# Attention values: one fp32 product against two fp32r products with GpSimd splitting and summing the probabilities

### Which function is being tuned?

```python
rw = _gating(hidden_states, sim_matrix, gates)
q = jnp.einsum('bte,bted->btd', rw, jnp.einsum('btc,ecd->bted', hidden_states, q_proj))
k = jnp.einsum('bte,bted->btd', rw, jnp.einsum('btc,ecd->bted', hidden_states, k_proj))
v = jnp.einsum('bte,bted->btd', rw, jnp.einsum('btc,ecd->bted', hidden_states, v_proj))
scores = jnp.einsum('bqd,bkd->bqk', q, k) * scale          # head dimension 64
scores = jnp.where(causal, scores, -jnp.inf)
attn = jnp.einsum('bqk,bkd->bqd', jax.nn.softmax(scores, axis=-1), v)
mixed = attn[:, :, None, :] * rw[..., None]
return jnp.einsum('bted,edc->btc', mixed, o_proj)
```

### What was edited?

The value product becomes two fp32r products. ScalarE takes the exponential twice from the same scores, once rounded to fp32r (`p_h`) and once in fp32 (`p_t`); GpSimd subtracts them (`p_l`). The values are kept rounded beside their remainders, as 128 columns (`v_two`), split by GpSimd during the projections. The first product takes all 128 columns with `p_h`, the second the 64 rounded columns with `p_l`. The column of ones is gone: GpSimd adds up the probabilities of a chunk in `p_sum`, and TensorE sums that over the partitions. The result lies in two halves, which ScalarE and VectorE copy and add in place of ScalarE's three copies. The value product alternates between banks 4 and 1, the small transposes share bank 0 alone, and the order constants differ.

```diff
@@ -86,10 +85,10 @@
     return REP[s] * CHUNKS, REP[s] * TILES
 
 
-PE_COST = {"prep": 0.9, "low": 0.0, "max": 0.23, "nm": 0.22, "st": 0.46, "pv": 0.86, "sum": 0.9, "rw": 0.9, "bc": 0.0, "og": 0.87}
-PV_LAG = 2
-BC_AHEAD = 2
-OUT_FROM = 1.1
+PE_COST = {"prep": 0.9, "low": 0.0, "max": 0.23, "nm": 0.22, "st": 0.46, "pv": 0.46, "sum": 0.9, "rw": 0.9, "bc": 0.0, "og": 0.87}
+PV_LAG = 3
+OUT_FROM = 2.6
+BC_AHEAD = 2.4
 PREP_AT = 1.2
 PREP_ROW_END = 12.7
 LOW_FROM = 3.9
...
@@ -119,11 +118,13 @@
 
 def outputs(c):
 
-    events = []
-    for g in range(E // 2 + BC_AHEAD):
-        events += [("bc", c, g)] if g < E // 2 else []
-        events += [("og", c, g - BC_AHEAD)] if g >= BC_AHEAD else []
+    events = [("og", c, g) for g in range(E // 2)]
     return events[:-2] + [("sum", c, 0)] + events[-2:]
+
+
+def with_spreads(placed):
+
+    return placed + [(at - BC_AHEAD, ("bc", *e[1:])) for at, e in placed if e[0] == "og"]
 
 
 def maxima(c):
...
@@ -141,7 +142,7 @@
         main, out, late = attention(c), outputs(c - 1) if c else [], [] if last else maxima(c + 1)
         total = sum(PE_COST[e[0]] for e in main + out + late) + 2.0
         row_end = (c + 1) % PER_ROW == 0
-        placed = spaced(main, 0.0, total) + spaced(out, OUT_FROM, total) + [(0.0, ("rw", c, 0))]
+        placed = spaced(main, 0.0, total) + with_spreads(spaced(out, OUT_FROM, total)) + [(0.0, ("rw", c, 0))]
         if not last:
             after_prep = PREP_ROW_END if row_end else PREP_AT
             start = after_prep + MAX_FROM if c else 0.0
...
@@ -169,7 +171,8 @@
 
 
 SHARED = [e for e in ORDER if e[0] in ("nm", "sum", "rw")]
-SHARED_BANKS = (0, 1)
+SHARED_BANKS = (0,)
+VALUE_BANKS = (4, 1)
 
 
 def prep_bank(c):
...
@@ -186,9 +189,11 @@
     return SHARED[n] if n >= 0 else (None, 0, 0)
 
 
-PT_RING = 4
+PT_RING = 3
+HI_RING = 5
+LO_RING = 3
 PARTS = 4
-ATT = 3
+ATT = 2
 SLOTS = 8
 LOWS = 2
 
...
@@ -327,20 +332,24 @@
-        qkv = sb("qkv", [P, TILES, VONE])
+        qkv = sb("qkv", [P, TILES, QKV])
+        v_two = sb("v_two", [P, TILES, 2 * HD], F32R)
+        p_sum = sb("p_sum", [P, 2, CHUNK])
+        p_h = sb("p_h", [P, HI_RING, CHUNK], F32R)
+        p_l = sb("p_l", [P, LO_RING, CHUNK], F32R)
-        sum_s = sb("sum_s", [HD + 1, 2, CHUNK])
+        small = sb("small", [P, 2, CHUNK])
+        rw_t, att_h = small[0:E, :, :], small[HD:P, :, :]
-        rw_t = sb("rw_t", [E, 2, CHUNK])

...
@@ -480,7 +489,7 @@
                     normalised(s, par, par)
 
                 pool.wait_ge(sem("xn_ready", s), after(C0 + 1))
-                for tile, value in ((k_one[HD:HD + CT, :].bitcast(F32), 1.0), (qkv[:, :, QKV:VONE], 1.0)):
+                for tile, value in ((k_one[HD:HD + CT, :].bitcast(F32), 1.0),):
                     own.did(nc.gpsimd.memset(tile, value))
                     own.settle()
 
...
@@ -497,17 +506,51 @@
                     nc.gpsimd.tensor_tensor(qkv[:, bass.ds(n, 1), 0:QKV].rearrange("p o d -> p (o d)"), prod[:, q, 2, :], prod[:, q, 3, :],
                                             ALU.add).then_inc(sem("qkv_done", s), 1)
 
+                def split(c):
+
+                    tiles = slice(CT * c, CT * (c + 1))
+                    pool.wait_ge(sem("qkv_done", s), after(N0 + CT * (c + 1) - 1))
+                    own.did(nc.gpsimd.tensor_copy(v_two[:, tiles, 0:HD], qkv[:, tiles, 2 * HD:QKV]))
+                    own.settle()
+                    nc.gpsimd.tensor_tensor(v_two[:, tiles, HD:2 * HD], qkv[:, tiles, 2 * HD:QKV], v_two[:, tiles, 0:HD].bitcast(F32),
+                                            ALU.subtract).then_inc(sem("v_split", s), 1)
+
                 def chunk(c, par, ahead):
                     for t in range(CT):
                         gather(c, par, t)
                         if ahead and t == 1:
                             normalised(s, c + 2, par)
+                        if c and t == 1:
+                            split(c - 1)
 
                 for i in range(0, CHUNKS // 2 - 1):
                     for par in range(2):
                         chunk(2 * i + par, par, True)
                 for par in range(2):
                     chunk(CHUNKS - 2 + par, par, False)
+                split(CHUNKS - 1)
+
+                def remainder(c, k):
+
+                    n = nth(s, ("st", c, k))
+                    pool.wait_ge(sem("exp_done", s), n)
+                    if n > LO_RING:
+                        pool.wait_ge(sem("pv_done", s), n - LO_RING)
+                    cols = slice(max(k - CT * (c % PER_ROW), 0) * P, CHUNK)
+                    nc.gpsimd.tensor_tensor(p_l[:, PLACE["st", c, k] % LO_RING, cols], p_t[:, PLACE["st", c, k] % PT_RING, cols],
+                                            p_h[:, PLACE["st", c, k] % HI_RING, cols].bitcast(F32), ALU.subtract).then_inc(sem("p_low", s), 1)
+                    if k == 0:
+                        if C0 + c > 1:
+                            pool.wait_ge(sem("sum_done", s), C0 + c - 1)
+                        nc.gpsimd.tensor_copy(p_sum[:, c % 2, :], p_t[:, PLACE["st", c, k] % PT_RING, :]).then_inc(sem("p_added", s), 1)
+                    else:
+                        pool.wait_ge(sem("p_added", s), n - 1)
+                        nc.gpsimd.tensor_tensor(p_sum[:, c % 2, cols], p_sum[:, c % 2, cols], p_t[:, PLACE["st", c, k] % PT_RING, cols],
+                                                ALU.add).then_inc(sem("p_added", s), 1)
+
+                for kind, c, k in ORDER:
+                    if kind == "st":
+                        remainder(c, k)
 
             def heads(s):
 
...
@@ -813,21 +856,25 @@
 
                 def values(c, k):
 
-                    pe.wait_ge(sem("exp_done", s), nth(s, ("st", c, k)))
-                    if k == 0 and C0 + c:
-                        pe.wait_ge(sem("att_ready", s), ATT * (C0 + c))
+                    pe.wait_ge(sem("p_low", s), nth(s, ("st", c, k)))
+                    if k % CT == 0:
+                        pe.wait_ge(sem("v_split", s), C0 + PER_ROW * (c // PER_ROW) + k // CT + 1)
+                    if k == 0 and C0 + c > 1:
+                        pe.wait_ge(sem("att_ready", s), ATT * (C0 + c - 1))
                     cols = slice(max(k - CT * (c % PER_ROW), 0) * P, CHUNK)
-                    nc.tensor.matmul(bank(4)[0:HD + 1, cols], qkv[:, ROW_TILES * (c // PER_ROW) + k, 2 * HD:QKV + 1],
-                                     p_t[:, PLACE["pv", c, k] % PT_RING, cols], start=(k == 0), stop=(k == key_tiles(c) - 1),
+                    tile, dst = ROW_TILES * (c // PER_ROW) + k, bank(VALUE_BANKS[c % 2])
+                    high, low = p_h[:, PLACE["st", c, k] % HI_RING, cols], p_l[:, PLACE["st", c, k] % LO_RING, cols]
+                    nc.tensor.matmul(dst[:, cols], v_two[:, tile, :], high, start=(k == 0), stop=False, skip_group_check=True)
+                    nc.tensor.matmul(dst[0:HD, cols], v_two[:, tile, 0:HD], low, start=False, stop=(k == key_tiles(c) - 1),
                                      skip_group_check=True).then_inc(sem("pv_done", s), 1)
 
                 def sums(c, n):
 
-                    pe.wait_ge(sem("att_ready", s), ATT * (C0 + c + 1))
+                    pe.wait_ge(sem("p_added", s), nth(s, ("st", c, key_tiles(c) - 1)))
                     shared_left(("sum", c, n))
                     for t in range(CT):
-                        last = nc.tensor.matmul(bank(shared_bank(("sum", c, n)))[:, t:t + 1], sum_s[HD:HD + 1, c % 2, t * P:(t + 1) * P],
-                                                ones[HD:HD + 1, 0:1], start=True, stop=True)
+                        last = nc.tensor.matmul(bank(shared_bank(("sum", c, n)))[:, t:t + 1], p_sum[:, c % 2, t * P:(t + 1) * P],
+                                                one_col, start=True, stop=True)
                     last.then_inc(sem("sum_done", s), 1)
 
                 def weights(c, n):
...
@@ -1156,9 +1203,12 @@
                 def probabilities(c, k):
 
                     act.wait_ge(sem("st_done", s), nth(s, ("st", c, k)))
+                    if nth(s, ("st", c, k)) > HI_RING:
+                        act.wait_ge(sem("pv_done", s), nth(s, ("st", c, k)) - HI_RING)
+                    cols = slice(max(k - CT * (c % PER_ROW), 0) * P, CHUNK)
+                    nc.scalar.activation(p_h[:, PLACE["st", c, k] % HI_RING, cols], bank(6 + PLACE["st", c, k] % 2)[:, cols], ACT.Exp, scale=HD ** -0.5)
                     if nth(s, ("st", c, k)) > PT_RING:
-                        act.wait_ge(sem("pv_done", s), nth(s, ("st", c, k)) - PT_RING)
-                    cols = slice(max(k - CT * (c % PER_ROW), 0) * P, CHUNK)
+                        act.wait_ge(sem("p_added", s), nth(s, ("st", c, k)) - PT_RING)
                     nc.scalar.activation(p_t[:, PLACE["st", c, k] % PT_RING, cols], bank(6 + PLACE["st", c, k] % 2)[:, cols], ACT.Exp,
                                          scale=HD ** -0.5).then_inc(sem("exp_done", s), 1)
 
...
@@ -1166,10 +1216,8 @@
 
```

(23 more changed lines are left out.)

### What did one profiled run look like?

How to read it: one execution, slowest core, us unless ns; L and a number is a source line. 1 busy time by engine, 2 the same in 40 slices (tenths; PEclk the granted TensorE clock), 3 DMA queues, 4 the chain that set the end, 5 groups by cost and what they waited for, 6 DMA issues and landing times.

```text
span 1127.8 us, 15323 instructions
## 1 busy us (share of the span) xinstructions
PE 940.0 (83%) x5062; PEld 742.8 (66%) x5062; DVE 765.6 (68%) x2145; ACT 491.5 (44%) x1060; POOL 336.6 (30%) x358
## 2 busy tenths in 40 slices
PE   1828763738799999899989987979999999999994
PEld 1526532525589999766566655769999856666664
DVE  4476749576778989766366715769898966456623
ACT  2436573426544555533434235535554543333330
POOL 1525550325656766400000002137676500000000
PEclk9968876868989999899999998989999989999998
DMA  6000000000000000042232220000000032223223
GB/s 209 1 0 1 1 1 0 1 0 1 0 1 1 1 1 1 3 143 70 72 96 85 71 72 1 1 1 2 1 1 2 1 119 82 67 85 97 71 72 94
DMA packets 27326, 43.06 MB, mean 38 GB/s; under 512 B 4976, under 2 KB 9072, under 8 KB 26992
## 3 DMA queue, kind: packets, MB, share of 16 engines
q1 hardware_dynamic: 27248, 42.09, 11.9%
HBM read 39.45 MB, written 2.62 MB: 37 GB/s over the span
## 4 chain that ended last, share of the span: by engine, by line
PE 70%; DVE 16%; issue 7%; ACT 5%; POOL 1%; DMA 0%; DVEq 0%; ACTq 0%
PE PS L729 22%; PE PS L847 11%; PE PS L820 10%; PE PS L784 3%; PE PS L808 2%; PE PS L809 2%; PE PS L624 2%; PE PS L711 2%; PE PS L654 2%; DVE X L1666 2%; PE PS L829 1%; PE PS L575 1%; DVE xn L1347 1%; PE PS L580 1%; PE PS L639 1%
## 5 line engine op out<-in xcount | busy, mean ns | idle before, releaser
L1121 ACT ACTIVATE prod<-PS,gate_s 128x192 f32<-128x192 f32 x384 | 140.5, 418 | 124.9 <-PE PS L729 120.4
L1590 DVE SCALAR_TENSOR_TENSOR acc<-PS,gate_s,acc 128x192 f32<-128x192 f32 x512 | 188.0, 406 | 7.1 <-PE PS L729 5.5
L729 PE MATMUL PS<-wqkv_h,xt_h 128*128 128x384 f32 x512 | 181.3, 354 | 2.1 <-ACT prod L1121 2.0
L729 PE MATMUL PS<-wqkv_l,xt_h 128*128 128x384 f32 x512 | 174.0, 340 | 0.0
L729 PE MATMUL PS<-wqkv_h,xt_l 128*128 128x384 f32 x512 | 174.0, 340 | 0.0
L1162 ACT ACTIVATE p_t<-PS 128x512 f32<-128x512 f32 (+3 forms) x160 | 83.7, 531 | 184.2 <-PE PS L811 110.7
L847 PEld LDWEIGHTS PS<-late,mx_s 128*128 128x128 f32 x1024 | 131.5, 195 | 49.0 <-issue 23.5
L847 PE MATMUL PS<-late,mx_s 128*128 128x128 f32 x1024 | 139.1, 282 | 20.9 <-DVE mx_s L1658 14.3
L820 PE MATMUL PS<-p_t,qkv 128*65 128x512 f32 (+3 forms) x320 | 143.6, 534 | 0.0
L1626 DVE TENSOR_REDUCE row_max<-PS 128x1 f32<-128x512 f32 (+3 forms) x160 | 93.4, 608 | 52.7 <-PE PS L784 36.1
L729 PEld LDWEIGHTS PS<-wqkv_h,xt_h 128*128 128x128 f32 x512 | 97.3, 190 | 11.8 <-DVE acc L1590 3.7
(11 more groups left out here) (241 smaller groups left out, 1689.7 us busy)
## 6 DMA issues: line engine op xcount, KB each, us to landing
mx_s<-spread SPq DMA_DIRECT2D x256, 128.0 KB, 2.9
out_dram<-X SPq DMA_DIRECT2D x1, 2048.0 KB, 8.7
raw<-wqkv_dram SPq DMA_DIRECT2D x1, 1536.0 KB, 6.3
late<-late_dram SPq DMA_DIRECT2D x1, 1024.5 KB, 8.5
early<-early_dram SPq DMA_DIRECT2D x1, 745.5 KB, 4.2
spread<-rw_t SPq DMA_DIRECT2D x16, 32.0 KB, 1.6
raw<-split_dram SPq DMA_DIRECT2D x1, 384.0 KB, 8.6
w_gx<-w_in_dram SPq DMA_DIRECT2D x8, 1.0 KB, 2.0
```

What stands on the lines that cost most here:

```text
L729: last = nc.tensor.matmul(bank(4 + g % RING)[:, 0:2 * QKV], x_part[:, par, tok], w_part[:, cols], start=(m == 0), stop=(m == 2))
L1121: nc.scalar.activation(prod[:, t % 2, 2 * m + h, :], bank(4 + g % RING)[:, h * QKV:(h + 1) * QKV], ACT.Copy, scale=gate_s[:, par, t, e:e + ...
L1590: last = v.scalar_tensor_tensor(acc[:, q, h, :], y, weight, acc[:, q, h, :], ALU.mult, ALU.add)
```

### What were the times without the change?

| what | before |
|---|---|
| median of three runs | 1129.75 us (1128.2 to 1137.13) |
| the profiled execution's own time | 1129.84 us |
| its span in the trace | 1127.8 us |
| TensorE (PE) busy | 940.0 us, 83% |
| VectorE (DVE) busy | 765.6 us, 68% |
| ScalarE (ACT) busy | 491.5 us, 44% |
| GpSimd (POOL) busy | 336.6 us, 30% |
| granted TensorE clock, mean | 0.925 |
| value products (L820) | 480.0 us to 1102.3 us, in two stages |

### What happened to the run time?

The edit cost 6.9% of the run time.

The kernel became slower: 1208.74 us median of four runs against 1129.8 us, a ratio of 1.0695 (95% interval 1.0664 to 1.0726), or 79 us more.

What follows compares the result with a forecast made beforehand. TensorE was to bound chunks of 4 and 8 tiles, GpSimd those of 12 and 16. Four long chunks lose 7 us each, short ones give back some 10, gaps add 10: about 20 us more, 1150 us (1118 to 1182).

Steps and rivals of the forecast that it cites:

- the 10 us that it added for gaps between GpSimd's instructions: Attention stages: gaps of 0.1 us between GpSimd's instructions would add 10 us to the time.
- some 10 us in all: Short chunks of both attention stages: what they were said to give back together, against four long chunks losing 7 us each.
- TensorE sets the time before, and GpSimd becomes the bound in long chunks: Attention: TensorE busy 57.1 and 55.0 of 60 us before; after, GpSimd bounds chunks of 12 and 16 tiles.
- Each 128x512 operation takes GpSimd 1.27 to 1.30 us, so a chunk of 16 tiles needs 38 us of it: GpSimd's subtraction and addition: 2.6 us per full tile, 4.3 us for a chunk's three smaller ones, about 38 us in all.
- GpSimd's start in each chunk costs some 2 us, nothing more idles, so a long chunk takes 40 us: Chunks of 16 tiles: GpSimd waits some 2 us for scores, plus two exponentials; the chunk goes from 33 to 40 us.
- The chunks of 4 and 8 tiles give back 3 and 1.5 us, since TensorE bounds them with a cheaper product: Short attention chunks: TensorE stays their bound, so they go from 20 and 23.5 us to 17 and 22 us.
- At most 58 us to gain from the product: Value product, both stages: two fp32r products halve 0.86 us per full tile, at most 58 us if TensorE stays the bound.
- The way to the other side: GpSimd at 2.2 us per tile, long chunks about 33 us, time about 1112 us; faster by over 1% had chance 0.24.

### Why the prediction had the direction right and the size wrong

The prediction was 1150 us (1118 to 1182), some 20 us more than before; the kernel took 1208.74 us, 79 us more. The main cause of the slowdown is GpSimd's new work on the path of the value product. With GpSimd's two operations cut to 4 columns for each key tile and all else kept, the kernel took 1115.05 us; with the subtraction whole, 1132.99 us (each in one run); with both whole, 1208.74 us. The addition alone, which no value product waits for directly, costs 76 us, since it doubles the time that GpSimd takes for a tile and VectorE's long waits come with it. The 79 us are thus about 15 us gained without GpSimd's load, and some 94 us lost to it. At least 28 us of these are conflicts with VectorE over SBUF: with two of VectorE's conflicting operations changed and GpSimd's work whole, the kernel took 1180.47 us. A third conflicting operation was left in that run and took up to 6.58 us instead of 0.17, so how the other 65 us divide between conflicts and GpSimd's mere rate was not separated.

Where the forecast missed, for both stages together (the first stage's differences, doubled): the chunks of 16 key tiles took 57 us more, where it had 28; the chunks of 4 and 8 tiles 13 us more, where it had 18 us less; the chunks of 12 tiles and the last outputs 9 us more, where it had nothing; and the 10 us that it added for gaps between GpSimd's instructions did not come. (Its text says that the short chunks give back "some 10 us in all"; its own lengths for them give 18, and only with these does its sum come to 20.) Two steps failed, then, about equally: nothing but a short start idles GpSimd in a long chunk, and TensorE bounds the short chunks with a cheaper product.

Point by point, each step of the prediction in a few words:

- *TensorE sets the time before, and GpSimd becomes the bound in long chunks.* Right. In chunks of 16 key tiles GpSimd was busy 38.2 of 46.1 and 46.6 us, where it had no work before.
- *Each 128x512 operation takes GpSimd 1.27 to 1.30 us, so a chunk of 16 tiles needs 38 us of it.* Right by number, and partly by luck: it was busy 38.2 us, but only because conflicts stretched operations that alone add up to less. In the change the mean of a 128x512 addition was 1.42 us in one stage, and up to 1.74 us beside VectorE's multiplication, which itself rose from 684 to 1142 ns. With one input of that multiplication moved to PSUM, and one other conflicting VectorE operation gone, GpSimd's went back to 1.27 us, VectorE's to 680 ns, and GpSimd was busy 35.6 us of a long chunk: its instructions start every 1.21 to 1.25 us back to back, without gaps, and the first of a chunk's additions is a copy of 0.61 us.
- *GpSimd's start in each chunk costs some 2 us, nothing more idles, so a long chunk takes 40 us.* This step failed: GpSimd idled 7.9 and 8.3 us of the two long chunks of the first stage. The start took the 2 us. But a small VectorE operation of 0.17 us waited for the rest of GpSimd's unbroken run (8.41 us); TensorE waited 6.8 us for a maximum behind it, and GpSimd then 5.3 us for a value product to free a place in its ring (8.69, 6.9 and 3.8 us in the second long chunk, where TensorE waited for the multiplication behind it). The rest is idle time at the chunk's end, 0.7 and 2.6 us. Removing that one operation changed nothing (1208.61 us): the next VectorE operation with two SBUF inputs waited 9.18 us in its place. With that one changed too, the long chunks took 42.7 and 39.7 us: in the first a third operation waited 6.55 us, in the second none did, and GpSimd idled 4.1 us.
- *The chunks of 4 and 8 tiles give back 3 and 1.5 us, since TensorE bounds them with a cheaper product.* This step failed too. In the second row of the batch (first stage) they took 20.3 and 24.6 us against 19.8 and 23.5 before, and those of the first row, with what lies between, 34.6 against 29.8 us. GpSimd is not the reason in the second row, as without its load they still took 20.0 and 24.6 us; in the first row 3.0 of the 4.8 us stayed without it.
- *At most 58 us to gain from the product.* Only 15 us came, with GpSimd's load gone. The product itself did become cheaper, about as was said: at a granted clock of 1.00 the two products follow each other in 0.23 us, 0.46 us in all against 0.86, and in that run the last chunk of 16 tiles, with a granted clock of 1.00 as before, had TensorE busy 23.6 us instead of 28.8 us. The rest was given back around it.
- *The way to the other side: GpSimd takes 2.2 us for a tile, and long chunks end at about 33 us.* It did not come: without the two conflicts a tile's two operations took GpSimd about 2.46 us back to back. By its own numbers (13 full tiles at 2.2 us, 4.3 us for the smaller ones, 2 us of start) the chunk would have been 35 us.
- *Unnamed in the prediction:* the last output of a stage grew by 2.2 us, and by 2.5 us without GpSimd's load.

What gave the gain back is read from the trace of the run without GpSimd's load, and was not isolated by a run of its own. ScalarE now copies one half of a result and VectorE adds the other to it, two additions of 0.70 us each, before the first multiplication by the experts' weights can start: TensorE waited 12.8 us in the first stage for these multiplications (4.8 us of it in the last output), 7.2 us before. Its matmuls also waited 4.4 us for the second exponentials; before, they show no wait for an exponential. The new order and the single bank for the small transposes were in that run too, and what each is worth was not tested. And in most stretches with new waits the granted clock was lower. Two pairs of value products of full tiles from one chunk of that run (timeline), and the clock of the stretches around them (the third number from the end of a line, the second the share of DMA):

```profile
616.85 0.63 PE L868 MATMUL PS<-p_h,v_two 128*128 128x512 f32 x1
617.28 0.63 PE L869 MATMUL PS<-p_l,v_two 128*64 128x512 f32 x1
...
628.65 0.40 PE L868 MATMUL PS<-p_h,v_two 128*128 128x512 f32 x1
628.88 0.40 PE L869 MATMUL PS<-p_l,v_two 128*64 128x512 f32 x1
```
```profile
613.00:618.00 5.00, 3.78 (x15) 3.29 (x16) 3.75 (x8) 3.72 (x8) 0.37 (x3) 0.66 0.06 14
626.00:631.00 5.00, 5.00 (x34) 4.02 (x34) 3.85 (x7) 1.77 (x4) 1.02 (x4) 1.00 0.27 96
```

In the first pair the second product starts 0.43 us after the first, in the other pair 0.23 us after. The first stretch holds a wait of TensorE of 2.27 us for the weighted values, and its granted clock is 0.66; the other has no idle time and a clock of 1.00. At the lower of the two levels (1.2 GHz) a pair costs 0.86 us, as much as the old fp32 product took in the chain of before, at the upper one (2.4 GHz), so a pair made there saves nothing on it. Over the stage the granted clock of this run was 0.88 to 0.94 in five of eight stretches and 0.74 in the last, where before it was 1.00 in six of eight.

On the conflict, the Trainium skill, page "SBUF — State Buffer", section "Who interferes with whom", says that a VectorE instruction with two SBUF inputs contends with a GpSimd instruction that reads SBUF, that one-input instructions such as `tensor_scalar` can contend in a two-port mode, and that the one that issues second blocks until the other is done. The traces here agree on which instructions conflict: the two-input multiplication and two `tensor_scalar` operations on 128x4 elements stretched, while maxima read from PSUM did not, and the multiplication with one input in PSUM stayed at 680 ns. They differ on how long: here the loser waited through several GpSimd instructions in a row, 8.4 us, and not through one of 1.26 us.

### What carries over to other kernels?

Price work that is moved to an idle engine by the longest stretch that needs it, not by the mean: GpSimd had 70% of the span free, but the chunks with the most key tiles had too little time for two operations of 1.26 us each tile. Check which instructions of VectorE run beside it and where their inputs lie, because a conflict delays everything behind the instruction in VectorE's queue; and take away all conflicting instructions together, since removing one hands its wait to the next, which happened here twice. A cheaper matmul shows in the time only where TensorE stays fed; here most stretches with new waits ahead of it also had a lower granted clock than before.

### What did the runs show of the hardware that was not expected?

- A VectorE operation on 128x4 elements took 0.17 us without GpSimd's load and up to 8.69 us with it. It ended only when GpSimd's back-to-back run did.
- GpSimd starts operations of 1.26 us every 1.21 to 1.25 us, with no gap. Twice in a stage the last 8 to 9 us of such a run left VectorE no turn; earlier in the same run six VectorE multiplications in a row went on beside GpSimd, at 1.53 us each against GpSimd's 1.72 us. What decides between the two was not found out.
- GpSimd's copy of 128x512 took 0.61 us, half of its addition.
